# State-space phase: the norm's small chain on GpSimd, the states' last columns copied by ScalarE

**Trace summary.** The page is one execution under the profiler, slowest core; times in us unless marked ns, Lnnn a source line. Parts: engine busy times, 40 slices in busy tenths (PEclk is TensorE's granted clock), DMA queues, the critical chain, the costliest instruction groups (busy, mean ns, idle before and its releaser), DMA issues. The chain is left out here.

```text
span 2343.5 us, 29358 instructions
## 1 busy us (share of the span) xinstructions
PE 1904.5 (81%) x8108; PEld 1259.1 (54%) x8108; DVE 1637.5 (70%) x3765; ACT 1253.2 (53%) x2153; POOL 1192.1 (51%) x1001
## 2 busy tenths in 40 slices
PE   7779999977899997678787778568896499977888
PEld 5657767745667765223243334246673266555666
DVE  5656676653666675389999899958885445555887
ACT  4446666632666665466465566326663333323665
POOL 1236555540555554467778678825552024332555
PEclk8779999968999998789899899979996679877999
DMA  6023323300323331111111112112330000001223
GB/s 152 1 74 106 105 99 103 99 1 2 119 96 106 104 100 60 46 45 64 64 63 55 55 55 73 63 32 78 90 92 0 0 1 1 1 1 49 86 83 110
DMA packets 82807, 148.31 MB, mean 63 GB/s; under 512 B 14967, under 2 KB 22388, under 8 KB 82676
## 3 DMA queue, kind: packets, MB, share of 16 engines
q1 hardware_dynamic: 82676, 146.79, 19.5%
HBM read 143.07 MB, written 3.67 MB: 63 GB/s over the span
## 5 line engine op out<-in xcount | busy, mean ns | idle before, releaser
L851 POOL TENSOR_TENSOR mlp_hl<-mlp_h,mlp_hh 128x512 fp32r<-128x512 f32 x416 | 535.6, 1289 | 457.5 <-ACT mlp_hh L802 449.0
L867 PE MATMUL bank<-mlp_xh,f_hi 128*128 128x512 f32 x800 | 342.4, 428 | 73.5 <-DVE mlp_h L740 58.6
L802 ACT ACTIVATE mlp_hh<-mlp_h 128x512 fp32r<-128x512 f32 x416 | 261.9, 629 | 251.5 <-PE bank L869 135.6
L1642 POOL TENSOR_TENSOR ssm_dbu<-ssm_du,ssm_bs 128x512 f32<-128x512 f32 x256 | 317.7, 1273 | 33.9 <-DVE ssm_st L1555 33.9
L868 PE MATMUL bank<-mlp_xl,f_hi 128*128 128x512 f32 x800 | 320.9, 401 | 0.0
L728 DVE SCALAR_TENSOR_TENSOR bank<-bank,bu_sb,mlp_sil 128x512 f32<-128x512 f32 x256 | 193.8, 757 | 181.8 <-ACT mlp_sil L814 178.2
L869 PE MATMUL bank<-mlp_xh,f_lo 128*128 128x512 f32 x800 | 320.2, 400 | 0.0
L740 DVE TENSOR_TENSOR mlp_h<-bank,mlp_wb 128x512 f32<-128x512 f32 x384 | 265.6, 692 | 29.9 <-issue 9.7
L1819 PE MATMUL bank<-ssm_sc,ident 128*128 128x512 f32 x512 | 263.5, 640 | 1.0 <-DVE ssm_sc L1570 1.0
L1734 ACT ACTIVATE bank<-ssm_delta,ssm_negA 128x512 f32<-128x512 f32 x256 | 171.4, 687 | 156.2 <-DVE ssm_st L1555 151.4
L867 PEld LDWEIGHTS bank<-mlp_xh,f_hi 128*128 128x128 f32 x800 | 154.4, 193 | 142.7 <-DVE mlp_h L740 86.1
(11 more groups left out here) (406 smaller groups left out, 3495.6 us busy)
## 6 DMA issues: line engine op xcount, KB each, us to landing
mlp_wb<-mlp_rows SPq DMA_DIRECT2D x512, 128.0 KB, 2.9
ssm_bs<-ssm_rows SPq DMA_DIRECT2D x64, 512.0 KB, 3.5
mlp_wb<-mlp_rows SPq DMA_DIRECT2D x128, 256.0 KB, 3.2
X<-in_L_attn_a_x SPq DMA_DIRECT2D x4, 512.0 KB, 5.9
out<-X SPq DMA_DIRECT2D x8, 256.0 KB, 3.5
st<-in_L_ffn_w SPq DMA_DIRECT2D x3, 512.0 KB, 5.0
mlp_rows<-mlp_wT SPq DMA_DIRECT2D x16, 64.0 KB
ssm_in_w<-in_L_attn_a_in_w SPq DMA_DIRECT2D x1, 256.0 KB
```

The source lines that it names most:

```text
L802: nc.scalar.activation(D["hh"][:, b, :], D["h"][:, b, :], ACT.Copy).then_inc(m_hh, 1)
L851: nc.gpsimd.tensor_tensor(D["hl"][:, b, :], D["h"][:, b, :], D["hh"][:, b, :].bitcast(FP32), ALU.subtract).then_inc(m_hl, 1)
L867: nc.tensor.matmul(dst, weights(k, q, 0), hi, start=start, stop=False)
L1642: G.tensor_tensor(D["dbu"][:, u % DBU_RING, :], D["du"][:, c % 2, blk, :], D["bs"][:, g % 2, n % GROUP, :], ALU.mult).then_inc(s_dbu, 1)
```

**Timings so far.**

- median of three timed runs: 2342.99 us (2342.81 to 2343.61)
- the profiled execution, its time: 2345.26 us
- the profiled execution, its span: 2343.5 us
- PE (TensorE) busy: 1904.5 us, 81%
- DVE (VectorE) busy: 1637.5 us, 70%
- ACT (ScalarE) busy: 1253.2 us, 53%
- POOL (GpSimd) busy: 1192.1 us, 51%
- first and last scan of the phase start at: 976.3 us and 1534.6 us

**Computes.**

```python
x = x + _L1_attn_a_ref(_layernorm(x, axis=-1), norm_scale, in_w, ...)

xn = x * jax.lax.rsqrt(jnp.mean(x * x, axis=-1, keepdims=True) + EPS) * norm_scale   # EPS 1e-6
proj = xn @ in_w + in_b                       # h and gate, 256 wide each
conv = silu(causal 4-tap convolution of h)
ts, Bm, Cm = split(conv @ xproj_w)            # 64, 16, 16
delta = jax.nn.softplus(ts @ dt_w + dt_b)
A = -jnp.exp(A_log)                           # 256 x 16
def step(state, inp):
    h_t, d_t, g_t, B_t, C_t = inp
    dA = jnp.exp(A[None, :, :] * d_t[:, :, None])
    new = dA * state + d_t[:, :, None] * B_t[:, None, :] * h_t[:, :, None]
    y = jnp.einsum('bin,bn->bi', new, C_t) + D * h_t
    return (new, y * g_t)
# scan over the 1024 steps, then ys @ out_w + out_b
```

**Change tried.** The norm's chain (square of the layer norm's factor, times the variance, plus 1e-6, power -1/2, and the products for the factor and the shift, all on 128x4) is issued by GpSimd in one piece behind its first power, where before VectorE had five of these operations in four pieces and GpSimd the power alone. VectorE's statistics wait for the chain of the part before. The copies of the states' last columns go from VectorE to ScalarE, behind a wait for the scan, and the scans wait for these copies where they overwrite or read them. (Left out of the diff: the declarations of the semaphores, s_rpow taken out, s_last put in, and an unused semaphore g_ind of another phase taken out.)

```diff
@@ -1437,15 +1437,15 @@
             "tensor": [("h", -1), ("c0", 1), ("c1", 2), ("g", 3), ("ts", 6), ("bc", 7), ("dt", 8), ("result", 10), ("norm", 13)],
             "scalar": [("h", 0), ("c0", 2), ("c1", 3), ("g", 5), ("silu", 6), ("ts", 7), ("xn0", 7), ("bc", 8), ("dt", 9),
                        ("exp", 10), ("ln", 11), ("mid", 11), ("xn1", 12), ("norm", 14)],
-            "vector": [("stats0", 2), ("rms0", 3), ("scale0", 5), ("stats1", 6), ("rms1", 7), ("scale1", 9), ("w", 11), ("result", 13)],
-            "gpsimd": [("y0", 1), ("y1", 2), ("pow0", 3), ("rpow0", 4), ("bias", 5), ("pow1", 7), ("rpow1", 8), ("rest", 9),
+            "vector": [("stats0", 2), ("stats1", 6), ("w", 11), ("result", 13)],
+            "gpsimd": [("y0", 1), ("y1", 2), ("pow0", 3), ("bias", 5), ("pow1", 7), ("rest", 9),
                        ("low", 12), ("sum", 12), ("delta", 13), ("du", 14)]}
         SSM_FIRST = {
             "tensor": ("norm", "h", "c0", "c1", "g", "ts", "bc", "dt"),
             "scalar": ("xn0", "xn1", "norm", "h", "c0", "c1", "g", "silu", "ts", "bc", "dt", "exp", "ln", "mid"),
-            "vector": ("stats0", "rms0", "scale0", "stats1", "rms1", "scale1", "w"),
-            "gpsimd": ("pow0", "rpow0", "pow1", "rpow1", "rest", "low", "sum", "delta", "du")}
-        LN_PIECES = ("stats0", "rms0", "scale0", "stats1", "rms1", "scale1", "pow0", "pow1", "rpow0", "rpow1", "xn0", "xn1", "norm")
+            "vector": ("stats0", "stats1", "w"),
+            "gpsimd": ("pow0", "pow1", "rest", "low", "sum", "delta", "du")}
+        LN_PIECES = ("stats0", "stats1", "pow0", "pow1", "xn0", "xn1", "norm")
         DONE_PIECES = ("result", "bias")
 
         def ssm_order(lane, prep, ahead, front, back):
@@ -1512,22 +1512,10 @@
             V = nc.vector
 
             def prep(what, c):
-                if what[:-1] in ("stats", "rms", "scale"):
+                if what[:-1] == "stats":
                     i = c * 2 + int(what[-1])
-                if what[:-1] == "stats":
+                    e.wait_ge(s_nb, i)
                     ln_vector_stats(e, i + ln0, i, negate=True)
-                elif what[:-1] == "rms":
-                    e.wait_ge(ln_rstd_done, i + (ln0 + 1))
-                    V.tensor_tensor(D["ms"][:, :], ln_rstd[:, :], ln_rstd[:, :], ALU.mult).then_inc(s_rms, 1)
-                    e.wait_ge(s_rms, i * 4 + 1)
-                    V.tensor_tensor(D["ms"][:, :], D["ms"][:, :], ln_mv[:, :, 1], ALU.mult).then_inc(s_rms, 1)
-                    e.wait_ge(s_rms, i * 4 + 2)
-                    V.tensor_scalar(D["ms"][:, :], D["ms"][:, :], 1e-6, None, ALU.add).then_inc(s_rms, 1)
-                elif what[:-1] == "scale":
-                    e.wait_ge(s_rpow, i + 1)
-                    V.tensor_tensor(ln_rstd[:, :], ln_rstd[:, :], D["ms2"][:, :], ALU.mult).then_inc(s_rms, 1)
-                    e.wait_ge(s_rms, i * 4 + 4)
-                    V.tensor_tensor(ln_nb[:, :], ln_nm[:, :], ln_rstd[:, :], ALU.mult).then_inc(s_nb, 1)
                 elif what == "w":
                     e.wait_ge(s_exp, c + 1)
                     V.scalar_tensor_tensor(D["ez"][:, :, :], D["uz"][:, :, :], 1.0, D["ez"][:, :, :],
@@ -1552,6 +1540,10 @@
                     u = c * UNITS + 2 * n + blk
                     e.wait_ge(s_da, u + 1)
                     e.wait_ge(s_dbu, u + 1)
+                    if c % 2 == 0 and 2 * n >= RING:
+                        e.wait_ge(s_last, c // 2 * UNITS + 2 * n + blk + 1 - RING)
+                    elif c and 2 * n < RING:
+                        e.wait_ge(s_last, (c + 1) // 2 * UNITS)
                     V.tensor_tensor_scan(D["st"][:, u % RING, :], DABANK[u % 3][:, :], D["dbu"][:, u % DBU_RING, :],
                                          D["last"][:, 2 * n + blk:2 * n + blk + 1] if c % 2 else 0.0,
                                          ALU.mult, ALU.add).then_inc(s_scan, 1)
@@ -1559,9 +1551,6 @@
                     finish(c - 1)
                 u = c * UNITS + 2 * n
                 e.wait_ge(s_scan, u + 2)
-                if c % 2 == 0:
-                    for blk in range(2):
-                        V.tensor_copy(D["last"][:, 2 * n + blk:2 * n + blk + 1], D["st"][:, (u + blk) % RING, W - 1:W])
                 e.wait_ge(s_bc, c * SSM_N + n + 1)
                 for blk in range(2):
                     u = c * UNITS + 2 * n + blk
@@ -1579,15 +1568,23 @@
             G = nc.gpsimd
 
             def prep(what, c):
-                if what[:-1] in ("pow", "rpow"):
+                if what[:-1] == "pow":
                     i = c * 2 + int(what[-1])
-                if what[:-1] == "pow":
                     if i:
                         e.wait_ge(xn_ready, i + ln0)
                     ln_pool(e, i + ln0)
-                elif what[:-1] == "rpow":
-                    e.wait_ge(s_rms, i * 4 + 3)
-                    G.tensor_tensor(D["ms2"][:, :], D["ms"][:, :], minus_half[:, 0:SUP], ALU.pow).then_inc(s_rpow, 1)
+                    e.wait_ge(ln_rstd_done, i + (ln0 + 1))
+                    G.tensor_tensor(D["ms"][:, :], ln_rstd[:, :], ln_rstd[:, :], ALU.mult).then_inc(s_rms, 1)
+                    e.wait_ge(s_rms, i * 5 + 1)
+                    G.tensor_tensor(D["ms"][:, :], D["ms"][:, :], ln_mv[:, :, 1], ALU.mult).then_inc(s_rms, 1)
+                    e.wait_ge(s_rms, i * 5 + 2)
+                    G.tensor_scalar(D["ms"][:, :], D["ms"][:, :], 1e-6, None, ALU.add).then_inc(s_rms, 1)
+                    e.wait_ge(s_rms, i * 5 + 3)
+                    G.tensor_tensor(D["ms2"][:, :], D["ms"][:, :], minus_half[:, 0:SUP], ALU.pow).then_inc(s_rms, 1)
+                    e.wait_ge(s_rms, i * 5 + 4)
+                    G.tensor_tensor(ln_rstd[:, :], ln_rstd[:, :], D["ms2"][:, :], ALU.mult).then_inc(s_rms, 1)
+                    e.wait_ge(s_rms, i * 5 + 5)
+                    G.tensor_tensor(ln_nb[:, :], ln_nm[:, :], ln_rstd[:, :], ALU.mult).then_inc(s_nb, 1)
                 elif what == "bias":
                     e.wait_ge(xn_ready, c * 2 + (ln0 + 2))
                     at = slice(c * SPB, (c + 1) * SPB)
@@ -1734,13 +1731,21 @@
                     S.activation(DABANK[u % 3][:, :], D["delta"][:, c % 2, blk, :], ACT.Exp,
                                  scale=D["negA"][:, blk, n:n + 1]).then_inc(s_da, 1)
 
+            def back(c, n):
+                if c % 2 == 0:
+                    for blk in range(2):
+                        u = c * UNITS + 2 * n + blk
+                        e.wait_ge(s_scan, u + 1)
+                        S.activation(D["last"][:, 2 * n + blk:2 * n + blk + 1], D["st"][:, u % RING, W - 1:W],
+                                     ACT.Copy).then_inc(s_last, 1)
+
             S.preload_act_table(ACT.Ln)
             S.activation(D["negA"][:, :, :], ssm_A_log[:, :, :], ACT.Exp).then_inc(s_neg, 1)
             e.wait_ge(s_neg, 1)
             S.activation(D["negA"][:, :, :], D["negA"][:, :, :], ACT.Copy, scale=-1.0).then_inc(s_neg, 1)
             e.wait_ge(s_const, 1)
             e.wait_ge(s_neg, 2)
-            ssm_order("scalar", prep, 1, front, nothing)
+            ssm_order("scalar", prep, 1, front, back)
             e.sem_inc(xT_ready, NSUP)
 
         def ssm_tensor(e, ln0):
```

More of the change, by code:

```diff
@@ L253, in build @@
         s_bs = [sem("s_bs0"), sem("s_bs1")]
-        (s_const, s_neg, s_sel, s_rms, s_rpow, s_nb, s_prod, s_evac, s_silu, s_rest, s_mid, s_low, s_ez, s_exp, s_w, s_ln, s_sum, s_delta, s_du,
+        s_last = sem("s_last")
+        (s_const, s_neg, s_sel, s_rms, s_nb, s_prod, s_evac, s_silu, s_rest, s_mid, s_low, s_ez, s_exp, s_w, s_ln, s_sum, s_delta, s_du,
          s_bc, s_sent, s_da, s_dbu, s_scan, s_mult, s_acc, s_y, s_y3, s_out, s_oadd, s_pb) = (sem("s_" + n) for n in (
@@ L257, in build @@
              "sel",
-             "rms", "rpow", "nb",
+             "rms", "nb",
              "prod", "evac",
@@ L273, in build @@
              "pb"))
-        (g_const, g_ind, g_pconst, g_bias, g_open, g_opened, g_gate, g_rows, g_turn, g_xc, g_bm, g_b0, g_b0used, g_vk, g_vkused, g_kw, g_e, g_D, g_s,
+        (g_const, g_pconst, g_bias, g_open, g_opened, g_gate, g_rows, g_turn, g_xc, g_bm, g_b0, g_b0used, g_vk, g_vkused, g_kw, g_e, g_D, g_s,
          g_c, g_oT, g_oTused, g_o, g_um, g_t, g_T, g_state, g_post, g_sq, g_pow, g_y, g_down, g_add) = (sem("g_" + n) for n in (
              "const",
-             "ind",
              "pconst",
@@ L1900, in ml_vector @@
             nc.vector.tensor_copy(D["heads"][:, :, :].rearrange("p g (h d) -> p (g h) d", d=32),
-                                  D["head"][:, :, None].to_broadcast([P, MH, 32])).then_inc(g_ind, 1)
+                                  D["head"][:, :, None].to_broadcast([P, MH, 32]))
             e.wait_ge(g_bias, 1)
```

**Forecast.** The prediction took VectorE to bound the scans, busy 519 of 560 us. Copies 8 plus chain 31, less 12 of stalls and 6 from ScalarE's copies, gave 21 us, so 2322 us, range 2304 to 2336 us.

**Effect.** Run time went down by 1.1%.

The kernel went from 2342.9 us (median of 4 runs, 2338.72 to 2343.61) to 2316.4 us (median of 4 runs, 2310.37 to 2321.14). The ratio is 0.9889, with a 95% interval of 0.9863 to 0.9916: 26.5 us, or 1.1%, faster. The forecast was 2322 us.

The account below looks back on a forecast made before the run.

Parts of the forecast that it names:

- VectorE bounds the scans, so what leaves it shortens the phase nearly one for one.: In the scans VectorE is busy 519 of 560 us; work taken off it shortens them until another engine's order binds.
- The chain's removal gives about 31 us.: Three sequences prepared inside the loop: products and factor 4.1, 4.0, 9.9 us, 11.4 us waiting for GpSimd's power, two short operations.
- the two short operations: Chain operations on VectorE inside the loop, added without a size of their own to reach about 31 us.
- 12 us come back as stalls at the scan's input, as VectorE already stalls there for 16.2 us.: GpSimd's five added operations per part delay its next scan input; VectorE stalls 4 us in each of three sequences.
- The copies give 8 us.: 64 pairs of copies leave VectorE, each having held the product behind it back by only 0.13 us.
- ScalarE's copies cost 6 us.: Even halves: copies delay ScalarE's pieces by up to 1 us a state; VectorE waits for exponentials or GpSimd, 6 us.
- The strongest way to the other side: ScalarE, held at every copy, delays GpSimd's chain and scan inputs: 45 us lost against 39 removed; chance of slower 0.05.
- 39 us were forecast: Time removed from VectorE in the scans: 8 us for the copies and 31 us for the chain.
- 18 us were forecast: Time given back in the scans: 12 us of stalls at scan inputs and 6 us from ScalarE's copies.
- The forecast of 21 us: Net gain in the scans: 8 + 31 - 12 - 6 = 21 us.

**Why the forecast was right, and where its sum was off.**

The main cause is the norm's chain, five small operations on 128x4 that VectorE did six times in the loop. (The scans are the stretch from the start of the first scan to that of the last. An even half is the first half of a sequence; in three of the four of them the norm of the next sequence is made. C's spread is TensorE's copy of C over the partitions, which each of VectorE's products needs.) With the chain alone moved to GpSimd, the stretch of the scans fell from 558.3 to 529.6 us and the kernel to 0.9869 of its time before (0.9849 to 0.9888); with the chain and the copies both moved it is 530.2 us and 0.9889 (0.9863 to 0.9916). On VectorE the chain cost 22.0 us of busy time and 11.4 us of waiting, for arithmetic that needs 0.16 us an operation when GpSimd is idle and 0.20 us on GpSimd.

- **"VectorE bounds the scans, so what leaves it shortens the phase nearly one for one."** Right for the chain: 33.4 us of it left VectorE and 28.7 us were gained. Not right for the copies, which left it and brought 1.5 us of scans on their own, because its next waits are for engines that do not come earlier. Over the whole change VectorE lost 26.1 us of busy time and the scans 28.1 us; the kernel went from 2343 to 2316 us, and 2322 us was forecast.
- **"The chain's removal gives about 31 us."** Right within 2.4 us: 33.4 us, as the two short operations took 4.0 us and not the 1.6 us left for them. What the forecast did not say is why the operations were long. Two costs are shown. The wait for GpSimd's power: with the second chain one state later and everything else as before, the scans took 544.2 us, 14.1 us less. And operations held until GpSimd's running ones end: of 30 inside the loop, 14 took 0.94 us or more and ended 17 to 23 ns behind a 128x512 operation of GpSimd. With that later order and all operations of the chain cut into 128x1 columns, which are never held, the chain took 15.8 us in place of 28.5 us and the scans 534.0 us. So with the chain still on VectorE, 24.3 of the 28.1 us are had; the rest goes with its own 15.8 us, less the stalls that a chain on GpSimd makes.
- **"12 us come back as stalls at the scan's input, as VectorE already stalls there for 16.2 us."** This term was too large. 12.4 of the 16.2 us were one wait ahead of the first scan of all, outside the loop, which the row of a group does not tell. With the chain alone moved, the stalls of the even halves rose from 4.7 to 10.2 us, by 5.5 us; with the copies moved as well, by 9.5 us. The mechanism, one wait a sequence (ahead of the tenth state's scan, whose input GpSimd makes behind the chain), was there: 2.3 us, and 3.4 us with the copies on ScalarE, where 4 us were forecast.
- **"The copies give 8 us."** On their own they gave 1.5 us of scans (556.8 us; ratio 0.9978, 0.9955 to 1.0), and with the chain already gone nothing (529.6 and 530.2 us). A pair does hold its product back by 0.13 us, but VectorE waits some states later for TensorE, whose spread of C stands behind the convolution's and the output projection's matmuls in its program, and for ScalarE. In the even half without a norm, 1.6 of 2.8 us came back as such waits.
- **"ScalarE's copies cost 6 us."** They cost what the copies gave. In the step from the chain alone to the whole change, waits for C's spread rose from 15.3 to 20.9 us, stalls of the even scans from 10.2 to 14.2 us, those of the odd ones from 2.3 to 3.3 us, and one operation held by GpSimd by 1.1 us; against this stand 8.3 us of copies and 2.1 us of gaps at them. Together the copies were forecast as 8 less 6 us and measured as about 10 less 11 us. Both terms were too small, and it is luck that their errors cancel.
- **"The strongest way to the other side is 0.7 us lost in each of 64 states, 2349 us."** It did not occur: the even half without a norm took 67.2 us before and 66.4 us after, so ScalarE's copies lose VectorE no time in a plain state.

The sum for the chain is 33.4 us, less 5.5 us of stalls and 2.3 us by which an operation is now held longer, plus 2.2 us less waiting for C's spread and 0.9 us at the odd scans: 28.7 us, as measured. For the whole change, VectorE's slots lose 33.4 us of chain, 8.3 us of copies and 2.1 us of gaps, 43.8 us where 39 us were forecast, and 15.6 us come back where 18 us were forecast (9.5 us at the even scans, 0.1 us at the odd ones, 3.4 us at C's spread, 3.4 us of held operations, less 0.8 us at the halves' ends): 28.2 us, against 28.1 us measured. The forecast of 21 us is 7 us short of that: 4.8 us too little taken off, and 2.4 us too much given back.

Left open: a kernel with the change and GpSimd's second chain one state later took 2299.55 us (ratio 0.9818, 0.9788 to 0.9848), while its scans took 527.3 us, 2.9 us less than with the change. The rest of the difference lies outside the scans, in code that is the same. There TensorE's granted clock also differs between executions: it was 0.86 and 0.88 in the same stretch of two of them, 802.0 and 794.9 us long. But all four runs of that kernel lie below all four with the change.

**What to carry to other kernels.**

A tiny VectorE operation whose mean is four or ten times its shortest is not work but a wait: compare its end with that of GpSimd's running operation, and if they agree, move it to GpSimd, cut it into single columns, or put it where GpSimd is idle. Before that, look at the idle time in front of it: here half of the gain was had by asking for the result one state later. Taking 0.13 us off each of 64 steps is worth it only if the next wait of that engine is not for another engine that is fixed in time; look a few steps further down the timeline for where it would give the time back.

**What the hardware showed that was not expected.**

- Some VectorE operations with all tensors in SBUF were held while GpSimd ran: 128x4 products at 155 ns at the shortest and up to 2284 ns (3390 ns in the kernel before with the second chain one state later), 128x4 tensor_scalar with one tensor at 170 ns, and up to 2375 ns, 128x1024 scalar_tensor_tensor at 1218 ns, and up to 2368 ns (3105 ns in the changed kernel with GpSimd's second chain one state later). The long 128x4 operations inside the loop, 51 over the eight traces, all ended 16 to 33 ns behind the end of a 128x512 operation of GpSimd. Never held were the scans and products with one operand in PSUM (1.19 to 1.29 us and 0.67 to 0.69 us), and 128x1 copies and tensor_scalars (142 to 215 ns).
- This agrees with the Trainium skill, page GPSIMD Engine Reference, section Specifications, which says that GpSimd shares its SBUF interfaces with VectorE and contends with VectorE instructions that have two SBUF inputs or run in a mode with two ports. The tensor_scalar of 128x4 would belong to the second kind by the Trainium skill, page VectorE: DVE Perf Modes, section Mode 2×_2P, which names tensor_scalar and tensor_copy on SBUF; no run here shows the mode itself, only that 128x4 waited and 128x1 did not.
- A held operation does not always get in between two of GpSimd's: the product issued at 1024.48 us ended at 1026.76 us, only with the last of a row of four (1026.73 us), though another of them had ended in between.
- GpSimd was hardly disturbed by VectorE: its 128x4 products took 197 to 204 ns in all places, its powers 1.00 to 1.04 us.
